# In layer 1, a pair's multiplication in two instructions, with the first bank's transposes released by the first

### Which function is being tuned?

```python
h = maximum(layernorm(x), 0)                       # x: 100000 x 64
sums   = segment_sum(edge_attr, src, 100000)       # 50000 edges x 64
counts = segment_sum(ones, src, 100000)
v_e  = sums / maximum(counts, 1)[:, None]
comb = concatenate([h, v_e, global_attr[batch]], 1)
out = batchnorm(relu(comb @ W1 + b1))              # layer 1
out = batchnorm(relu(out @ W2 + b2))
out = batchnorm(relu(out @ W3 + b3))
return x + out
```

### What was edited?

The multiplication of a pair becomes two instructions, one for each half of the 16 groups of 64 columns, and each signals `means_ready`; the second waits until the first has ended. TensorE starts the eight transposes into the first bank after the first signal and the eight into the second bank after the second. The single chunk and the tail keep one instruction. VectorE's `inverse(k)` is moved ahead of `see(k - 3, 1)`.

```diff
@@ means(k), GpSimd
-                g = 2 * NG if k < PAIRS else NG if k == PAIRS else TG
                 pool.wait_ge(inv_ready, k + 1)
-                nc.gpsimd.tensor_tensor(
-                    tile[:, 0:g * D].rearrange("p (g c) -> p g c", c=D),
-                    tile[:, 0:g * ROW].rearrange("p (g c) -> p g c", c=ROW)[:, :, 0:D],
-                    inverses(k, n, g).rearrange("p (g c) -> p g c", c=1).broadcast_to([n, g, D]),
-                    ALU.mult).then_inc(means_ready, 1)
+                parts = ((0, NG), (NG, 2 * NG)) if k < PAIRS else ((0, NG if k == PAIRS else TG),)
+                for a, z in parts:
+                    if a:
+                        pool.wait_ge(means_ready, 2 * k + 1)
+                    nc.gpsimd.tensor_tensor(
+                        tile[:, a * D:z * D].rearrange("p (g c) -> p g c", c=D),
+                        tile[:, a * ROW:z * ROW].rearrange("p (g c) -> p g c", c=ROW)[:, :, 0:D],
+                        inverses(k, n, z)[:, a:z].rearrange("p (g c) -> p g c", c=1).broadcast_to([n, z - a, D]),
+                        ALU.mult).then_inc(means_ready, 1)
@@ inverse(k), VectorE
                 if k >= 4:
-                    dve.wait_ge(means_ready, k - 3)
+                    dve.wait_ge(means_ready, 2 * (k - 3))
@@ VectorE's order
             for k in range(PAIRS + 2):
                 merge(k)
+                inverse(k)
                 if k >= 3:
                     see(k - 3, 1, z1_ready, z1_seen)
-                inverse(k)
@@ add_means(k), TensorE
-                pe.wait_ge(means_ready, k + 1)
+                pe.wait_ge(means_ready, 2 * k + 1 if k < PAIRS else PAIRS + k + 1)
                 if k < PAIRS:
                     for m in range(NG):
+                        if m == H:
+                            pe.wait_ge(means_ready, 2 * k + 2)
```

### What does the profiler show before the change?

How to read it: one execution, slowest core, us unless ns; L and a number is a source line. 1 busy time by engine, 2 the same in 40 slices (tenths; PEclk the granted TensorE clock), 3 DMA queues, 4 the chain that set the end, 5 groups by cost and what they waited for, 6 DMA issues and landing times.

```text
span 1362.2 us, 22287 instructions
## 1 busy us (share of the span) xinstructions
PE 942.3 (69%) x5190; PEld 655.8 (48%) x5190; DVE 925.8 (68%) x3460; ACT 732.8 (54%) x1672; POOL 722.7 (53%) x494
## 2 busy tenths in 40 slices
PE   2404487786777888787888866177777687775674
PEld 1303365565656666566666645055555421215553
DVE  4603478787778778787877753077887589895554
ACT  7403477676776777677677732022222267677800
POOL 5011278888888888888888888744445300000000
PEclk9855657767777666767666675589999889896666
DMA  8999956556556665566677653399788600006999
GB/s 319 406 352 396 350 93 125 103 95 114 108 103 99 114 111 95 109 135 134 138 149 145 116 98 18 43 369 337 260 273 273 206 33 0 1 1 245 419 419 391
DMA packets 138214, 248.48 MB, mean 182 GB/s; under 512 B 72572, under 2 KB 73532, under 8 KB 138172
## 3 DMA queue, kind: packets, MB, share of 16 engines
q1 hardware_dynamic: 75644, 208.37, 43.2%
q0 software_dynamic: 57344, 13.22, 16.9%
q10 hardware_dynamic: 5184, 26.36, 4.8%
HBM read 149.28 MB, written 98.61 MB: 182 GB/s over the span
## 4 chain that ended last, share of the span: by engine, by line
DMA 28%; POOL 25%; issue 15%; PE 12%; DVE 9%; SPq 6%; ACTq 3%; ACT 2%; DVEq 0%; POOLq 0%
POOL edge_sums L535 24%; DMA edge_sums<-Z 13%; DMA Z<-edge_sums 7%; PE ps L1262 7%; DMA Z<-in_x_dram 7%; SPq L378 3%; ACTq L1006 3%; DVE ps L845 2%; DVE work L829 2%; DVE Z L829 1%; DVE Z L600 1%; PE ps L1223 1%; PE ps L1144 1%; PE ps L1145 1%; ACT Z L965 1%
## 5 line engine op out<-in xcount | busy, mean ns | idle before, releaser
L535 POOL DMA_INDIRECT edge_sums<-Z x392 | 611.2, 1559 | 249.8 <-issue 112.0
L600 DVE TENSOR_SCALAR_CACHE_REDUCE Z<-Z 128x512 bf16<-128x512 int32 (+3 forms) x392 | 307.0, 783 | 0.0
L1127 PE MATMUL ps<-Z 128*128 128x512 bf16 (+3 forms) x392 | 117.5, 423 | 208.7 <-ACT Z L952 172.7
L980 ACT ACTIVATE Z<-work,small 128x64 f32<-128x64 f32 x718 | 248.5, 440 | 0.3 <-DVE small L739 0.3
L1144 PE MATMUL ps<-Z 128*128 128x66 f32 x784 | 217.9, 374 | 13.9 <-ACT Z L959 13.5
L1145 PE MATMUL ps<-Z 66*128 66x66 f32 x784 | 213.3, 368 | 0.0
L1144 PEld LDWEIGHTS ps<-Z 128*128 128x128 f32 x784 | 178.4, 280 | 28.9 <-ACT Z L959 19.2
L845 DVE BATCH_NORM_STATS2 ps<-Z (+2 forms) x294 | 181.1, 679 | 7.6 <-ACT Z L1094 7.3
L1127 PEld LDWEIGHTS ps<-Z 128*128 128x128 bf16 x392 | 47.2, 122 | 280.1 <-issue 228.0
L1145 PEld LDWEIGHTS ps<-Z 66*128 66x128 f32 x784 | 179.7, 282 | 0.0
L965 ACT COPY Z<-ps 128x264 f32<-128x264 f32 x98 | 37.3, 380 | 212.7 <-DMA edge_sums<-Z 196.4
(11 more groups left out here) (111 smaller groups left out, 1334.5 us busy)
## 6 DMA issues: line engine op xcount, KB each, us to landing
Z<-edge_sums SPq DMA_DIRECT2D x69, 520.0 KB, 5.0
edge_sums<-Z SPq DMA_DIRECT2D x36, 715.0 KB, 19.6
edge_sums<-Z ACTq DMA_DIRECT2D x36, 715.0 KB, 14.2
Z<-in_src_dram SPq DMA_DIRECT2D x48, 512.0 KB
Z<-in_x_dram SPq DMA_DIRECT2D x46, 512.0 KB, 10.1
out_dram<-Z SPq DMA_DIRECT2D x46, 512.0 KB, 9.6
work<-in_x_dram SPq DMA_DIRECT2D x89, 256.0 KB, 3.0
work<-edge_sums SPq DMA_DIRECT2D x26, 520.0 KB, 4.2
```

Source lines behind the costliest of these rows:

```text
L535: nc.gpsimd.indirect_dma_start(out=tables[t], out_offset=bass.IndirectOffsetOnAxis(ap=target[b][:, j:j + 1], axis=0), in_=rows[b][:, j * L ...
L600: nc.vector.tensor_scalar(sel[h][:, t, t * P:H * P].rearrange("q (i p) -> q i p", p=P), cols[:, j:H * (h + 1), :], srcf[b][:, j:j + 1], 0. ...
L980: ins = nc.scalar.activation(h_tile[b][0:n, g * D:(g + 1) * D], tile[0:n, g * D:(g + 1) * D], ACT.Relu, bias=small[0:n, NSHIFT + b, g:g + ...
L1127: nc.tensor.matmul(ps[:, h, q], high_mid[b][:, j, :], sel[h][:, t, q], start=(t == 0), stop=(t == H - 1))
```

### How fast was the old version?

| what | value |
|---|---|
| median of 3 runs | 1366.6 us (1363.48 to 1367.62) |
| the profiled execution's own time / its span | 1364.53 us / 1362.2 us |
| busy share PE, DVE, ACT, POOL | 69%, 68%, 54%, 53% |
| layer 1's multiplications (L580, POOL) | 50, from 888.4 to 1088.6 us |
| one multiplication, 128x1024 f32 | 1.90 us |

### Faster or slower?

Change in run time: -0.75%.

The changed kernel took 1357.13 us (median of 12 runs, 1350.61 to 1363.94), the kernel before 1367.08 us (12 runs, 1362.42 to 1371.13): a ratio of 0.9925 with a 95% interval of 0.9906 to 0.9945, about 10 us or 0.75% faster. The profiled execution's span is 1355.8 us (1362.2 before).

The account below looks back on a forecast made before the run. Layer 1's pair stage was taken as bound by the GpSimd-VectorE loop and by the loads; 35 multiplications gaining 0.3 us each made 10 us, giving 1356.5 us, range 1347 to 1365.

Parts of the forecast that it names:

- the GpSimd-VectorE loop: Layer 1's pair stage: multiplication, merge, statistic, reciprocal, next multiplication; 3.83 us, to fall to 3.3 to 3.6 us.
- The terms of that loop: Moving the reciprocal saves about 0.6 us; halving adds about 0.3; a merge held up to 1.9 is held about 1.
- the second floor: Layer 1's pair stage: loads issued when a merge ends land 5.33 us later, allowing 3.5 to 4.2 us a pair.
- The sum, 35 pairs by 0.3 us: From 940 to 1080 us, 35 multiplications at 4.0 us each were expected at 3.7, gaining 10 us.
- the first pairs: Layer 1's pair stage from 895 to 940 us, DMA share 0.97: nothing is gained.
- the early transposes: The first bank's transposes start about 0.9 us earlier; this pays only at the stage's end, 1 to 2 us.
- the risk of a slower kernel: Merge in the gap holds second half; fixed costs exceed 0.6 us by 0.15 a pair: about 1374 us, chance 0.07.

### Why was the prediction right, and where it missed?

**The main cause of the gain.** In the kernel before, a multiplication on GpSimd and a merge on VectorE could not run at the same time, and the reciprocal that releases the next multiplication stood behind the merge and a 0.69 us statistic. This loop took 3.83 us a pair and set the pace of layer 1's middle. Each part of the change shortens it: with the reciprocal moved ahead of the statistic alone the cycle fell to 3.37 us and the kernel took 1353.6 us (1367.2 before); with the multiplication in two halves alone it averaged 3.55 us, since a merge slips in between the halves, and the kernel took 1353.8 us; with both it took 1357.1 us. On the exclusion the Trainium skill, page "SBUF — State Buffer", section "Who interferes with whom", says that a VectorE instruction with two SBUF inputs contends with a GpSimd instruction that reads SBUF, and that the contention is an exclusive lock in which the issue order decides who is blocked. The traces agree: merges, which have two SBUF inputs and take 1.24 us alone, took up to 2.6 us and ended 1.09 to 1.10 us after the end of a multiplication that had begun before them.

**That the GpSimd-VectorE loop is a floor and falls to 3.3 to 3.6 us: right.** The changed kernel alternates between 2.57 and 4.12 us (3.35 on average) where every second merge takes the gap, and takes 3.63 us where none does; the middle as a whole took 3.51 us a pair.

**The terms of that loop: nearly right.** Moving the reciprocal was to save 0.6 us and saved 0.47 (3.83 to 3.37); the halving was to add 0.3 us and added 0.26 (1.90 to 2.16 us); a merge held up to 1.9 us was to be held about 1. Counted over the 1.24 us of a free merge, the longest hold fell from 1.37 to 0.75 us and the mean from 0.63 to 0.18.

**That the loads are the second floor: right, but lower than forecast; it is why the parts do not add up.** The forecast had the loop through the loads at 3.5 to 4.2 us a pair, from a load that lands 5.33 us after its issue. In the changed kernel two pairs take 6.69 us, 3.35 each, with a load that lands after 4.40 us. With half of each row of the second table left unloaded from the third pair on, the whole change falls to 3.00 us a pair and 1333.8 us, while the kernel with only the reciprocal moved stays at 3.37 us and takes 1341.9 us (the halving alone was not run with short loads). So with full loads the whole change is stopped by loads that land too late for the next gap; every second merge then waits for the next two halves as well. The kernel with only the reciprocal moved is stopped by its own loop at nearly the same pace (3.42 us a pair against 3.51, one trace each). Whether the whole change is truly slower than either part is not settled: the intervals of the ratios, 0.9906 to 0.9945 against 0.9890 to 0.9925 (the reciprocal alone) and 0.9891 to 0.9930 (the halving alone), overlap.

**The sum, 35 pairs by 0.3 us: too small in its place.** The 4.0 us a pair from which it set out is a mean that holds a 10 us wait between two merges at the end of the stage. Between the merges 14 and 45 of the stage the pace was 3.94 us, and these 31 pairs gained 0.43 us each, 13.4 us. That the total came out within a microsecond of the 1356.5 us that was forecast is luck: two stretches that were to gain nothing or a little lost 2.5 and 0.8 us instead.

**That the first pairs, while parked h is loaded as well, gain nothing: right in that, but they lost.** There the DMA engines were busy for 0.97 of the time, and the pairs up to merge 14 lost 2.5 us in the trace of the changed kernel. The other kernels with full loads also lost 0.9 to 1.7 us there, one trace each. With half of each row of the second table left unloaded the same pairs took 50.0 us in place of 56.1, so the loads hold them; why a faster loop loses time there was not tried.

**That the early transposes pay 1 to 2 us at the end of the stage: not seen.** With all sixteen transposes waiting for both halves the kernel took 1357.2 us, the same; the end of the stage took 24.7 us with the early release, 24.6 without it and 23.9 before, one trace each. There the chain of the changed kernel goes through loads of a parked h: one lands at 1068.0 us, the product of that h runs to 1070.0, and the transposes follow it. The multiplication they also need had ended at 1069.67 us, so for this pair an earlier release had nothing to bring forward.

**That the risk of a slower kernel (a merge in the gap holds the second half, on top of the fixed cost) would not win: right.** The second half is indeed held, 1.99 in place of 1.04 us, but it hides the reciprocal of the next pair, and the cycle is shorter for it.

### What carries over to other kernels?

Where two engines exclude each other, write down the loop through both, with what stands between the end of one and the release of the other; moving one small instruction ahead took out as much as splitting the large one, without a fixed cost. Two remedies for one loop add up only down to the next floor: look for it (here, how long after its issue a load lands) before building the second. A long instruction split in two opens a gap only for work whose data is already there.

### What did the runs show of the hardware that was not expected?

The exclusion works both ways. A merge that is waiting when GpSimd's first half ends goes first (1.22 to 1.24 us where it starts just as the gap opens), and the second half is then recorded with 1.99 us in place of 1.04; a pair of halves takes 3.0 to 3.2 us with a merge in it and 2.16 without. The second half waits on a semaphore for the first; whether a merge would also get in without that wait was not tried. VectorE's statistics (0.64 to 0.69 us) and reciprocals (0.23 to 0.25 us) run through a multiplication at their own pace.
